# Halved squares added to the scores by two-row matmuls in four row groups

**Profile.** One profiled execution on the slowest core, in us unless ns is written; L12 is line 12 of the kernel. 1 busy time (PEld: TensorE's weight loads), 2 busy tenths in 40 slices (PEclk: granted clock), 3 DMA queues, 4 the chain that ended last, 5 costly groups with the idle time before them and its releaser, 6 DMA issues.

```text
span 1344.3 us, 16308 instructions
## 1 busy us (share of the span) xinstructions
PE 1301.0 (97%) x5542; PEld 979.1 (73%) x5542; DVE 1120.5 (83%) x1551; ACT 869.5 (65%) x1302; POOL 150.3 (11%) x178
## 2 busy tenths in 40 slices
PE   7999999999899998999999999999999999999997
PEld 4566888878678876778888777778777777546554
DVE  6898887988999797886676899769899999885665
ACT  5445776446666577775565677656666665668886
POOL 0000110000000000000000100000000000077776
PEclk9999999999999998999999999999999999999999
DMA  9799998657876695665656889910111211599996
GB/s 353 236 328 337 359 338 304 218 187 245 303 252 233 192 332 192 216 226 186 207 193 200 289 301 328 353 42 1 40 56 55 71 55 61 180 330 377 365 380 253
DMA packets 87473, 308.31 MB, mean 229 GB/s; under 512 B 11360, under 2 KB 11488, under 8 KB 87392
## 3 DMA queue, kind: packets, MB, share of 16 engines
q1 hardware_dynamic: 78048, 280.01, 59.7%
q0 software_dynamic: 9344, 27.27, 5.8%
HBM read 303.04 MB, written 4.19 MB: 229 GB/s over the span
## 4 chain that ended last, share of the span: by engine, by line
PE 74%; DVE 11%; POOL 8%; issue 4%; ACT 2%; DMA 0%; POOLq 0%; ACTq 0%; DVEq 0%
PE ps L510 14%; PE ps L512 14%; PE ps L511 14%; POOL landing L1494 8%; PE ps L515 7%; PE ps L701 4%; PE ps L703 4%; PE ps L702 4%; PE ps L704 4%; DVE A_lo L1263 4%; PE ps L582 1%; PE ps L614 1%; DVE best_at L1359 1%; PE ps L544 1%; PE ps L616 1%
## 5 line engine op out<-in xcount | busy, mean ns | idle before, releaser
L747 ACT ACTIVATE A_hi<-ring 128x1024 fp32r<-128x1024 f32 x399 | 409.7, 1054 | 99.6 <-PE ps L512 81.9
L1263 DVE TENSOR_TENSOR A_lo<-ring,A_hi 128x1024 fp32r<-128x1024 f32 x354 | 416.5, 1216 | 7.1 <-ACT A_hi L747 6.9
L510 PE MATMUL ps<-A_hi,G_odd_hi 128*128 128x512 f32 x602 | 254.8, 423 | 12.2 <-DVE A_lo L1263 9.7
L512 PE MATMUL ps<-A_hi,G_odd_lo 128*128 128x512 f32 x602 | 236.4, 393 | 0.0
L511 PE MATMUL ps<-A_lo,G_odd_hi 128*128 128x512 f32 x602 | 235.7, 391 | 0.0
L747 ACT ACTIVATE scores<-ps,neg_sq 128x1024 f32<-128x1024 f32 x128 | 142.7, 1115 | 101.8 <-PE ps L704 101.7
L510 PE MATMUL ps<-A_hi,G_even_hi 128*128 128x512 f32 x428 | 174.2, 407 | 2.6 <-DVE A_lo L1263 2.6
L512 PE MATMUL ps<-A_hi,G_even_lo 128*128 128x512 f32 x428 | 167.1, 390 | 0.0
L511 PE MATMUL ps<-A_lo,G_even_hi 128*128 128x512 f32 x428 | 166.9, 390 | 0.0
L515 PE MATMUL ps<-ring,G_last 128*128 128x512 f32 x332 | 152.9, 592 | 0.0
L510 PEld LDWEIGHTS ps<-A_hi,G_odd_hi 128*128 128x128 f32 x602 | 113.8, 189 | 48.7 <-DVE A_lo L1263 16.4
(11 more groups left out here) (156 smaller groups left out, 1621.7 us busy)
## 6 DMA issues: line engine op xcount, KB each, us to landing
ring<-adj_t SPq DMA_DIRECT2D x524, 512.0 KB, 5.0
row_piece<-adj_rows POOLq DMA_DIRECT2D x32, 512.0 KB, 6.3
X<-x_rows SPq DMA_DIRECT2D x8, 256.0 KB, 7.4
scaled_rows<-G_last POOLq DMA_DIRECT2D x8, 256.0 KB, 3.4
landing<-scaled_rows,best_at POOLq DMA_INDIRECT x128, 5.3
out_rows<-X SPq DMA_DIRECT2D x8, 256.0 KB, 6.2
pack<-packed SPq DMA_DIRECT2D x1, 836.0 KB, 7.6
pack<-packed SPq DMA_DIRECT2D x1, 192.0 KB, 3.5
```

The lines of the kernel that those rows point to most:

```text
L510: mm(acc, G_hi[odd][:, kb, t, :], hi, start=start, stop=False)
L512: done = mm(acc, G_lo[odd][:, kb, t, :], hi, start=False, stop=stop)
L747: return nc.scalar.activation(out_ap, in_ap, func, **k)
L1263: v_.tensor_tensor(A_lo[:, s, :, :], ring[:, s, :, :], hi, ALU.subtract).then_inc(lower_ready, 1)
```

**Starting point.**

| what | before |
|---|---|
| time, median of three runs | 1345.64 us |
| profiled execution: its own time | 1346.38 us |
| profiled execution: span | 1344.3 us |
| granted TensorE clock, mean | 0.994 |
| PE busy | 1301.0 us (97%) |
| DVE busy | 1120.5 us (83%) |
| ACT busy | 869.5 us (65%) |
| L701 (squares, sq_aug), 256 matmuls | 109.5 us busy, mean 428 ns |
| L702, L703, L704 (products of z), 256 matmuls each | 100.3, 100.8, 100.2 us busy |
| L1355 MAX8 and L1359 FIND_INDEX8, 32 each | 141.1 and 141.3 us busy |
| L1494 gathers on GpSimd, 128 | 122.8 us busy, 44.2 us idle before |

**Reference program.**

```python
def _L3_gnn_ref(x, A, W1, b1, W2, b2, sigma, k):
    z = leaky_relu(_lap_mul(A, x) @ W1 + b1, negative_slope=0.1)
    sq = jnp.sum(z * z, axis=-1)
    d2 = jnp.maximum(sq[:, None] + sq[None, :] - 2.0 * (z @ z.T), 0.0)
    S = jnp.exp(-jnp.sqrt(d2 + 1e-10) / (2.0 * sigma))
    ranks = jnp.argsort(jnp.argsort(-S, axis=-1), axis=-1)
    S = jnp.where(ranks < k, S, 0.0)
    return _lap_mul(S + A, x) @ W2 + b2
```

**Patch.** The row of ones is now ones on all partitions. The two parts of the halved squares of a chunk go to two partitions of one of four groups of 32 partitions, chosen by the chunk, and `sq_aug` is no longer cleared. The opening matmul of a chunk contracts over these two partitions alone. From the second tile on, two pairs of chunks are opened one behind the other (four matmuls, in four row groups and four banks), and then both are closed with their three matmuls per chunk; the first tile opens and closes pair by pair.

```diff
+        aug_row = {c: 32 * (q % 2 * 2 + k) for q in range(4) for k, c in enumerate(columns[q])}
...
-            def pair_columns(i, q):
-
-                n, at_row = 4 * i + q, seek[i] % TPB * P
+            def open_columns(i, q):
+
+                n = 4 * i + q
                 if n >= len(score_banks):
                     pe.wait_ge(evicted, n - len(score_banks) + 1)
+                for bank, c in zip(score_banks[n % len(score_banks)], columns[q]):
+                    rows = slice(aug_row[c], aug_row[c] + 2)
+                    mm(ps[:, bank, :], ones2[rows, :], sq_aug[rows, c, :], start=True, stop=False)
+
+            def close_columns(i, q):
+
+                n, at_row = 4 * i + q, seek[i] % TPB * P
                 hi, lo = (z[:, seek[i] // TPB, at_row:at_row + P] for z in (z_hi, z_lo))
                 for bank, c in zip(score_banks[n % len(score_banks)], columns[q]):
-                    mm(ps[:, bank, :], ones2[:, :], sq_aug[:, c, :], start=True, stop=False)
                     mm(ps[:, bank, :], hi, z_hi[:, c, :], start=False, stop=False)
...
-                pair_columns(0, q)
+                open_columns(0, q)
+                close_columns(0, q)
...
-                for q in range(4):
-                    pair_columns(i, q)
+                for q in (0, 2):
+                    open_columns(i, q)
+                    open_columns(i, q + 1)
+                    close_columns(i, q)
+                    close_columns(i, q + 1)
...
-                act.wait_ge(aug_cleared, 1)
-                f(sq_aug[0:2, b, :], ps[0:2, GB, :], ACT.Copy).then_inc(aug_ready, 1)
+                act.wait_ge(u_ready, NB)
+                act.wait_ge(nat_full, 3 * NB)
+                f(sq_aug[aug_row[b]:aug_row[b] + 2, b, :], ps[0:2, GB, :], ACT.Copy).then_inc(aug_ready, 1)
...
-            g.memset(ones2[:, :].bitcast(fp32), 0.0).then_inc(ones_cleared, 1)
-            pool.wait_ge(ones_cleared, 1)
-            g.memset(ones2[0:2, :].bitcast(fp32), 1.0)
+            g.memset(ones2[:, :].bitcast(fp32), 1.0)
...
-            pool.wait_ge(u_ready, NB)
-            pool.wait_ge(nat_full, 3 * NB)
-            g.memset(sq_aug[:, :, :].bitcast(fp32), 0.0).then_inc(aug_cleared, 1)
```

More of the change, by code:

```diff
@@ L380, in gnn_stack @@
         sqparts_ready, sqrow_full, aug_ready = sem("sqparts_ready"), sem("sqrow_full"), sem("aug_ready")
-        ones_cleared, aug_cleared, part_full, evicted, scanned = (
-            sem("ones_cleared"), sem("aug_cleared"), sem("part_full"), sem("evicted"), sem("scanned"))
+        part_full, evicted, scanned = (
+            sem("part_full"), sem("evicted"), sem("scanned"))
         clamp_ready, dist_ready, simil_ready, deg2_ready, root2_ready = (
```

**Predicted.** The prediction took VectorE's scan to become the search's only limit, with TensorE's saving of some 24 us worth only VectorE's waits of 8.0 us: 1345.6 less 8.0 is 1337.6 us, range 1333.5 to 1352.

**Outcome.** New time over old: 0.9926, so faster.

The kernel takes 1336.66 us (median, 1335.55 to 1337.23) beside 1346.27 us for the kernel before in the same comparison; the ratio is 0.9926, 95% interval 0.9909 to 0.9943. The profiled execution took 1337.23 us, its span is 1335.4 us, 8.9 us less than before. The granted TensorE clock is 0.991 (0.994 before).

A forecast was written before the change was run, and what follows sets the result against it.

The forecast's parts named there:

- VectorE's scan of 32 tiles is a floor, and a faster TensorE is worth only VectorE's waits: In the search, MAX8 and FIND_INDEX8 (4.42 us each) for 32 tiles, about 283 us, stay; TensorE's gain counts only through VectorE's waits.
- The forecast sum of 8.0 us: VectorE's waits in the search: 5.1 us for similarities plus 2.9 us for a root, expected to close.
- Those waits are TensorE's lateness, reached through ScalarE: In the search, ScalarE makes similarities and root late, after moving out scores TensorE was late with; 8.0 us together.
- Four row groups run side by side: In the search, four opening matmuls at once need about 0.23 us, where four now cost 0.92 us.
- the prediction's strongest way to the other side: Openings run singly, emptying still paid: 0.32 us more in 64 groups, 20 us, about 1365 us; chance of slower by over 0.2%: 0.23.
- An opening group costs 0.55 us, and there are 64 of them: TensorE in the search: 0.23 us plus emptying of twice 0.16 us; saves 0.37 us in each of 64 groups, some 24 us.
- The rest of TensorE's saving becomes idle time: In the search, what TensorE saves beyond VectorE's 8.0 us of waits, out of some 24 us, is idle.
- The gathers move forward unchanged: At the kernel's end, the fixed chain of 128 gathers, 1.25 us each, starts about 8 us earlier, behind the scan.

**Why the prediction was right.**

**The cause.** The change makes TensorE faster in the search by letting four opening matmuls run at once, which saves it some 17 us. The kernel gains 9.6 us by the medians (8.9 us in the span of the profiled execution), because VectorE's scan, a MAX8 and a FIND_INDEX8 for each tile, had been waiting for TensorE for about that long and no longer: from the first MAX8 to the last it took 272.66 us before and 263.90 us after. The number that shows the cap: with the opening matmuls left out entirely this stretch took 263.91 us, and the kernel 1336.84 us beside 1336.66 us for the changed kernel.

**Step by step.**

- *VectorE's scan of 32 tiles is a floor, and a faster TensorE is worth only VectorE's waits.* Held. VectorE waited 5.1 us for similarities and 2.9 us for a root in the kernel before; both waits are gone, and from the first MAX8 to the last it takes 8.76 us less. The forecast sum of 8.0 us left out a third wait, of 0.40 us at 1008.90 us; the last 0.3 us stand in no row of waits.
- *Those waits are TensorE's lateness, reached through ScalarE.* Held in the main. With all similarities and roots from the second block on made a tile earlier by ScalarE, and TensorE as it was, VectorE waited for the last scores themselves (7.0 us in two waits) and the kernel took 1343.98 instead of 1346.35 us, so ScalarE's order alone is worth some 2 us. With the similarities of a single block moved, the waits only changed place and the time stayed (1346.22 beside 1346.57 us). So the two waits were not two separate costs: for the greater part they were the one distance by which TensorE was behind, seen where VectorE met it.
- *Four row groups run side by side.* Held: the four weight loads take 0.19 us together, and 0.76 us when all four use the same row group, with which the kernel took 1370.76 us. That is the prediction's strongest way to the other side, openings one after the other with the emptying still paid. It did not occur; its price was put too low, at 0.32 us a group and about 1365 us, where the group costs 1.32 us on one row group, 0.40 us more than before the change.
- *An opening group costs 0.55 us, and there are 64 of them.* This term was mis-sized: a group costs 0.64 us, and there are 62, as the first tile opens pair by pair. The saving is then 0.28 us in 62 groups, some 17 us instead of 24 us of TensorE's time. It did not show in the total because either is far above the 8 us that count.
- *The rest of TensorE's saving becomes idle time.* Held: from 875 to 1187 us TensorE is busy for 300.70 us, 309.96 us before, so about as much became idle as the kernel gained. Of this, 7.0 us are one wait behind the search; some lies inside it, where ScalarE waits for VectorE in its fixed order and empties the banks late.
- *The gathers move forward unchanged.* Held: the first one starts 9.04 us earlier, and from there to the end it is 168.9 us, 168.7 us before. They do not stand behind the whole scan, though: the first one waits for a store of rows that follows the last MAX8, and four FIND_INDEX8 come after that MAX8.

Some of the closeness of 1337.6 to 1336.66 us is luck. The kernel before took 1346.27 us in the comparison, not the 1345.6 us of the prediction's sum, and 0.49 us of the gain come from that store landing sooner; over all the runs here the wait for it lies between 4.6 and 6.9 us and does not follow the pace of the search.

The Trainium skill, page "TensorEngine Tiling (Array Packing)", section "Tiling Modes", says that tiles of the array can load weights and multiply in parallel and that changing the tiling mode drains the engine. The traces here agree with the first by the 0.19 us of four loads; for the second, two openings in row groups cost as much as four (0.63 and 0.64 us), as a price per switch would have it.

**What to carry to other kernels.**

When two engines are both nearly always busy, as here, a saving on one is worth the waits of the other and no more: add up those waits before costing the saving. Several such waits along one engine can be a single lag that shows in several places, so closing one alone may only move it. Row groups paid here only where enough small matmuls stand together: four per switch won 0.28 us of TensorE a group, while two per switch made the whole kernel 21 us slower. And a wait that a profile puts down to another engine is best compared with a run in which that engine cannot be the cause: the weight loads of the openings "waited for ScalarE" for 28.2 us in the changed kernel, and for 26.4 us on one row group, where TensorE was the limit.

**What was not expected of the hardware.**

Entering and leaving row groups is dear, and no dearer with four openings between than with two: 0.64 us for four and 0.63 us for two, where a full opening in a row of full matmuls costs 0.23 us. A two-row opening by itself saves nothing: on one row group, four of them took 1.13 us up to the next full matmul, leaving the row group included, where four full ones take 0.92 us.

With the openings left out, TensorE waited often, and its granted clock averaged 0.90 from 1050 to 1100 us, where it was busy for 44.10 of 50 us; in the kernel before it was 1.00 there. So part of that stretch ran at the lower of the two levels, 1.2 GHz, and the time did not suffer, since TensorE was not the limit.
